# Two-block kernel: x1 in finer parts, routing of block 1 later, and products without a reader ahead of block 1's attention

### What does this kernel compute?

```python
x = x + L0_attn(xn) + L0_ffn(xn)     # linear attention, 4 heads; 8 experts, top 2
xn = _layernorm(x)
x = x + L1_attn(xn, ...) + L1_ffn(xn, ...)

# L1_attn: 16 heads of 64, two null keys, q and k normalised by head, distance bias, causal
q = _l2norm(q) * q_scale
k = _l2norm(k) * k_scale
sim = einsum('bhid,bhjd->bhij', q, k) * 8 + dist * slopes
out = einsum('bhij,bhjd->bhid', softmax(where(causal, -max, sim)), v) @ w_out

# L1_ffn: softmax of the router's logits, two of four groups, then two of the experts
act = silu(gate) * up * combine
out = einsum('tei,ehi->th', act, w2_weight)
```

### What was edited?

- **Products ahead of the front.** `keep_awake(n)` issues n products of 128 x 512 from `wqk_h` into the bank `b_gate`, whose result is not read. 56 of them come after the small transpose and before the first turned rows, and three behind each projection at a step below 0 (six projections).
- **x1 in parts.** `x1(b)` had four parts in one step, every second step; now the first addition, the second addition, and the statistics come in three successive steps, a batch every three steps. Gathers are issued every three steps. POOL's waits for their landing are gone; DVE waits for it as before.
- **Groups.** Batches 2 and 3 have variances, roots and `rho` of their own at steps 7 to 10, batches 4 to 7 at steps 19 to 22; before, batches 2 to 7 had them together at steps 12 to 15.
- **`ON_DVE`** loses batch 1: its multiplication by `rn` is POOL's.
- **Later routing.** The router's inputs stand at steps up to 26 instead of 19, `ROUTE0` is 28 instead of 21, `SCATTER0` 38 instead of 31, the split of the weights 38 to 47 instead of 20 to 32, and the first expert tile is at step 55 instead of 49. By the same rule the last tile is at step 107, the gathers start at step 114 and the last addition is at step 130.

```diff
-        TILE0 = 3 * STEPS + 1
+        TILE0 = 3 * STEPS + 7
...
-        ON_DVE = (0, 1, 3)
+        ON_DVE = (0, 3)
...
-        LOGITS_AT = [2, 6, 16, 17, 17, 18, 18, 19]
-        SPLIT_AT = [20, 24, 28, 32]
-        ROUTE0 = STEPS + 5
-        SCATTER0 = 2 * STEPS - 1
+        LOGITS_AT = [2, 6, 13, 15, 23, 24, 25, 26]
+        SPLIT_AT = [38, 41, 44, 47]
+        ROUTE0 = 2 * STEPS - 4
+        SCATTER0 = 2 * STEPS + 6
...
+        GROUP_ENDS = (0, 1, 2, 4, B)
...
-            return slice(*((0, T), (T, 2 * T), (2 * T, TILES))[g])
+            return slice(T * GROUP_ENDS[g], T * GROUP_ENDS[g + 1])
...
-            def rows_landed(b):
-                pool.wait_ge(rows_taken[b % 2], 16 * 2 * T * (b // 2 + 1))
...
                 if s == -STEPS:
                     take_rows(0)
-                    rows_landed(0)
                     row_roots(0)
                     take_rows(1)
-                    rows_landed(1)
                 if s == -4:
                     row_roots(1)
-                if s % 2 == 0 and 0 <= s < 2 * (B - 2):
-                    take_rows(s // 2 + 2)
-                    rows_landed(s // 2 + 2)
-                if s == 13:
+                if s % 3 == 0 and 0 <= s < 3 * (B - 2):
+                    take_rows(s // 3 + 2)
+                if s == 8:
                     row_roots(2)
+                if s == 20:
+                    row_roots(3)
...
-            def x1(b):
+            def x1(b, parts=range(3)):
...
-                for c in range(2):
+                for c in [c for c in range(2) if c in parts]:
...
-                for t in range(T):
-                    ins = nc.vector.bn_stats(rowst[:, T * b + t], mine[:, t])
-                ins.then_inc(x1_stats, 1)
...
+                if 2 in parts:
+                    for t in range(T):
+                        ins = nc.vector.bn_stats(rowst[:, T * b + t], mine[:, t])
+                    ins.then_inc(x1_stats, 1)
...
-                if s % 2 == 0 and 2 <= s < 2 * (B - 1):
-                    x1(s // 2 + 1)
-                if s == 12:
-                    x1_variances(2)
-                if s == 15:
-                    x1_rhos(2)
-                    x1_normal(2)
-                if 16 <= s < 19:
-                    for b in range(2 * s - 29, min(2 * s - 27, B)):
-                        x1_normal(b)
+                if 2 <= s < 3 * (B - 2) + 2:
+                    x1((s - 2) // 3 + 2, [(s - 2) % 3])
+                if s in (7, 19):
+                    x1_variances(2 if s == 7 else 3)
+                if s in (10, 22):
+                    x1_rhos(2 if s == 10 else 3)
+                if s in (11, 13):
+                    x1_normal(2 + (s > 11))
+                if 22 <= s < 26:
+                    x1_normal(s - 18)
...
+            def keep_awake(n):
+
+                for _ in range(n):
+                    nc.tensor.matmul(b_gate, wqk_h[:, 0:P], wqk_h[:, 0:512], start=True, stop=True)
+
+            pe.wait_ge(pair_dve["hid"], PAIRS)
+            pe.wait_ge(wqk_lo, 2)
+            keep_awake(56)
+
             def front(s):
...
                     project_qk(b_front, t, w * HD1 + g * 512).then_inc(pe_proj, 1)
+                    if s < 0:
+                        keep_awake(3)
```

More of the change, by code:

```diff
@@ L1081, in x1 @@
                     dve.wait_ge(x1_set if c else x1_first, b + 1)
-                for t in range(T):
-                    ins = nc.vector.bn_stats(rowst[:, T * b + t], mine[:, t])
-                ins.then_inc(x1_stats, 1)
-                dve.wait_ge(x1_stats, b + 1)
-                for t in range(T):
-                    ins = nc.vector.bn_aggr(rowmv[:, T * b + t], rowst[:, T * b + t])
-                ins.then_inc(x1_aggr, 1)
+                if 2 in parts:
+                    for t in range(T):
+                        ins = nc.vector.bn_stats(rowst[:, T * b + t], mine[:, t])
+                    ins.then_inc(x1_stats, 1)
+                    dve.wait_ge(x1_stats, b + 1)
+                    for t in range(T):
+                        ins = nc.vector.bn_aggr(rowmv[:, T * b + t], rowst[:, T * b + t])
+                    ins.then_inc(x1_aggr, 1)
             def x1_variances(g):
                 tiles = group_tiles(g)
-                dve.wait_ge(x1_aggr, (1, 2, B)[g])
+                dve.wait_ge(x1_aggr, GROUP_ENDS[g + 1])
                 for i, (a, c) in enumerate(((1.0, LN_EPS), (1.0 + LN_EPS, LN_EPS * LN_EPS))):
```

### Where does the old version spend its time?

How to read it: one execution, slowest core, us unless ns; L and a number is a source line. 1 busy time by engine, 2 the same in 40 slices (tenths; PEclk the granted TensorE clock), 3 DMA queues, 4 the chain that set the end, 5 groups by cost and what they waited for, 6 DMA issues and landing times.

```text
span 727.1 us, 13187 instructions
## 1 busy us (share of the span) xinstructions
PE 614.8 (85%) x3695; PEld 476.6 (66%) x3695; DVE 416.1 (57%) x1517; ACT 436.6 (60%) x1197; POOL 309.8 (43%) x265
## 2 busy tenths in 40 slices
PE   2467499906888889999699999999999999998897
PEld 2456388803566667667577677777777777776666
DVE  7546265525566544897446665565655655656563
ACT  1745466604655535678557777677777777776452
POOL 3477700036665421338883233233222222388810
PEclk9999699965678865999979999999999999999699
DMA  9611223240111000101110010001001100012100
GB/s 334 218 48 43 73 77 92 59 144 14 31 30 29 1 1 0 33 31 34 33 41 27 9 30 24 16 23 30 23 16 30 30 17 15 20 37 59 51 23 8
DMA packets 33076, 33.75 MB, mean 46 GB/s; under 512 B 4512, under 2 KB 28992, under 8 KB 32240
## 3 DMA queue, kind: packets, MB, share of 16 engines
q1 hardware_dynamic: 28912, 24.52, 10.7%
q0 software_dynamic: 4096, 8.40, 4.1%
HBM read 19.85 MB, written 13.04 MB: 45 GB/s over the span
## 4 chain that ended last, share of the span: by engine, by line
PE 61%; DVE 14%; POOL 11%; issue 7%; DMA 4%; ACT 2%; SPq 0%; DVEq 0%; POOLq 0%; ACTq 0%
PE b_upB L1639 9%; PE b_last L1654 8%; PE b_upB L1626 4%; PE b_last L1522 4%; POOL sorted_rows L471 4%; PE b_rest L1703 4%; PE b_rest L1497 3%; POOL rn L525 3%; PE b_rest L1465 3%; PE b_upA L1342 2%; PE b_last L1342 2%; DMA taken<-expert_rows,pos 2%; PE b_upA L1573 2%; POOL taken L569 2%; PE b_rest L1674 2%
## 5 line engine op out<-in xcount | busy, mean ns | idle before, releaser
L525 POOL TENSOR_TENSOR rn<-ss,halves 128x8 f32<-128x8 f32 x64 | 110.6, 1728 | 247.0 <-DVE ss L1224 234.9
L799 ACT ACTIVATE prb<-prb,mneg 128x130 f32<-128x130 f32 (+1 forms) x256 | 115.2, 451 | 123.2 <-DVE mneg L1286 122.3
L1286 DVE CUSTOM_DVE_ANT_0 prb<-b_upB,bias 128x130 f32<-128x130 f32 (+1 forms) x256 | 84.1, 357 | 166.2 <-PE b_upB L1639 165.4
L1639 PE MATMUL b_upB<-qkT 64*128 64x258 f32 (+1 forms) x512 | 101.9, 401 | 18.0 <-DVE pnT L1296 17.9
L1654 PEld LDWEIGHTS b_last<-v,prT 128*128 128x128 f32 x768 | 107.2, 203 | 12.6 <-DVE qs_all L1272 5.5
L1654 PE MATMUL b_last<-v,prT 128*128 128x64 f32 x768 | 107.5, 279 | 3.6 <-DVE qs_all L1272 3.6
L1639 PEld LDWEIGHTS b_upB<-qkT 64*128 64x128 f32 x512 | 51.4, 200 | 48.8 <-issue 24.6
L471 POOL DMA_INDIRECT sorted_rows<-xf_all,pos x64 | 66.8, 1043 | 31.1 <-issue 17.9
L1703 PE MATMUL b_rest<-cst,prb 128*128 128x128 f32 x384 | 66.7, 284 | 0.3 <-issue 0.3
L808 ACT ACTIVATE prT<-b_rest 128x512 f32<-128x512 f32 (+1 forms) x128 | 61.4, 479 | 9.2 <-PE b_rest L1703 8.5
L1703 PEld LDWEIGHTS b_rest<-cst,prb 128*128 128x128 f32 x384 | 50.1, 157 | 21.3 <-issue 20.8
(11 more groups left out here) (279 smaller groups left out, 1270.2 us busy)
## 6 DMA issues: line engine op xcount, KB each, us to landing
moe_buf<-sorted_rows SPq DMA_DIRECT2D x20, 128.0 KB, 2.7
expert_rows<-moe_buf SPq DMA_DIRECT2D x20, 128.0 KB, 1.8
moe_buf<-sorted_rows SPq DMA_DIRECT2D x39, 64.0 KB, 1.9
expert_rows<-moe_buf SPq DMA_DIRECT2D x39, 64.0 KB, 1.5
sorted_rows<-v SPq DMA_DIRECT2D x2, 1024.0 KB, 6.8
bias<-w_up SPq DMA_DIRECT2D x1, 2048.0 KB, 13.3
down<-w_dn SPq DMA_DIRECT2D x2, 1024.0 KB, 9.2
moe_buf<-w_up SPq DMA_DIRECT2D x4, 512.0 KB, 4.1
```

The costliest lines, as they stand in the source:

```text
L525: nc.gpsimd.tensor_tensor(rn[hs], ss[hs], halves[:], ALU.pow).then_inc(pool_root, 1)
L799: nc.scalar.activation(prb[k % 3][:, i, 0:n], prb[k % 3][:, i, 0:n], ACT.Exp, scale=-1.0, bias=mneg[:, qt, h:h + 1], accum_out=lsum[:, qt, ...
L1286: nc.vector.tensor_tensor_reduce(prb[k % 3][:, i, 0:n], b_sim[i][:, 0:n], bias[:, h, KEYS - n:KEYS], 1.0, FMAX, ALU.add, ALU.min, mneg[:, ...
L1639: nc.tensor.matmul(b_sim[i][:, 0:n], qT[ch, hp, toks], kT[ch, hp, 0:n], start=True, stop=True).then_inc(pe_sim, 1)
```

### How long did it take before?

| what | us |
|---|---|
| median of 3 runs | 728.78 |
| lowest and highest | 723.15, 731.78 |
| the profiled execution | 728.96 |
| its span | 727.1 |
| PE busy | 614.8 (85%) |
| ACT busy | 436.6 (60%) |
| DVE busy | 416.1 (57%) |
| POOL busy | 309.8 (43%) |
| mean granted TensorE clock | 0.904 |

### What was expected?

PE was taken as the bound from batch 3 on, starved before that, in batch 0 by POOL. Gains of 2 + 27 + 5 - 4 + 4 = 34 us from the 727.1 span, plus 1.9 around it, gave 695 us, range 682 to 714.

### What happened to the run time?

The kernel now needs 5.0% less time.

The changed kernel takes 696.78 us (median of 4 runs, 686.93 to 700.18), the kernel before beside it 727.16 us (4 runs, 723.15 to 731.78). The ratio is 0.9496, with a 95% interval of 0.9361 to 0.9632; it leaves out two of the changed kernel's four runs (699.10 and 700.18 us) as disturbed, and the medians alone give 0.958. The forecast was 695 us, with a range of 682 to 714. The profiled execution took 694.46 us, its span is 692.6, so it can be set against the 728.96 and 727.1 of before.

What follows compares the result with a forecast made beforehand.

Steps and rivals of the forecast that it cites:

- 2 us gained: Start, before step 0: the extra products let step 0 begin at about 181 instead of 183.
- part 2: Batches 0 and 1: finer x1 and no wait of POOL for landings, 27 us gained.
- Batches 0 and 1 ... 118 against 145.3, 27 us gained: Steps 0 to 31: 107.1 us of work plus 11 for x1, routing and jitter; bounds 36 and 8.
- part 3: Batch 2 onward: routing and scatter six or seven steps later, credited with 5, minus 4 and plus 4 us.
- Batch 2 ... 5 us gained: Batch 2: scatters moved beside batch 3's rn, batch 2 at 55.5 us.
- Minus 4: Batches 3 to 6: six tiles leave batch 3, 10 us, and return at steps 100 to 107; 4 us lost net.
- Plus 4: Batch 7: late gathers move to steps 114 to 128, past its front; 4 us gained.
- rival d: End: the stall moves there, gathers in lock step end 18 us late; 713, or 720 to 724; chance 0.05.
- c: Start to late stretch: PE never starved, batches 0 and 1 gain 34; 684 us; chance 0.12.
- a: Start: the products do not hold the clock, the front runs at half as before; 698 us; chance 0.12.
- b: Batches 0 and 1: DVE takes POOL's place, PE still waits, half of the 27 is had; 708 us; chance 0.18.
- e: Batches 0 and 1: half clock throughout, slower at 766 us; chance 0.03.

Runs made afterwards that it cites:

- a4_none: The changed kernel without any of the products whose result is not read (no 56, no three behind each projection): 692.60 us, 0.9590 of the kernel before.
- b5_route: The kernel before with only the router's inputs spread and routing, scatter, split and expert tiles moved later: 712.50 us against 722.75, ratio 0.9882.
- c2_mod4: The changed kernel with the routing parts of steps 28 to 38 put at steps not divisible by four: 691.76 us, 0.9587 of the kernel before.
- c1_odd: The changed kernel with the late gathers and their additions one step earlier: 693.79 us against 720.33 for the kernel before, ratio 0.9613.
- c3_all: The changed kernel with 68 + 6 products, later x1 of batches 2 to 7, moved routing parts, earlier late gathers: 685.21 us, 0.9502 of before.

### Why the prediction came out right

**"56 products ... hide behind the gather", the fall near 164, back near 171, step 0 at 181:** right to about half a microsecond (160.1, 163.7, 170.5, 180.4). The front gains 2.2 us (19.3 to 17.1), just the sum that I gave, but by the threes: the 56 alone gain 0.2 at most. **"2 us gained"** was wrong as a term of the whole: I had POOL's gather in the sum of part 2 but not as the next thing late once step 0 comes earlier. At the start of batch 1 a4_none, without any product, is 0.4 us ahead.

**"Batches 0 and 1 ... 118 against 145.3, 27 us gained":** they took 108.4, so 37 gained, just past my bound of 36. The base of 107.1 was right to 1.3 us; the term that was mis-sized is the 11 us "for x1, routing and jitter". And the gain had another source than the paragraph said. I gave it to POOL's wait and the finer x1; b5_route shows that 20 of the 37 are the routing's, which part 3 credited only with what lies behind batch 1. "What starves PE in batch 0 is POOL" holds in part: its landing wait alone gave 3.7 us there. The row that told it was in front of me: 32.8 us at 0.53 for five steps, where I wrote that PE's waits take its clock, and I did not ask which change ends them.

**"Batch 2 ... 5 us gained":** 1.7. The scatters beside rn no longer stall steps 41 and 42 (17.5 us before, 8.2 after), but PE now waits 1.69 us at the end of step 33 for DVE, which has the routing's parts there, and the clock falls behind it (steps 33 and 34 take 4.1 + 7.9 us, before 2.9 + 4.7); c2_mod4, with the parts elsewhere, gets 4.7 of the 5.

**"Minus 4" for tiles:** 6.2 - 1.0 - 11.5 = -6.3. The 1.7 us for a tile was right: batch 6 takes 69.6 to 69.8 us in eight kernels with these tiles, 10.2 to 10.4 more than before for six of them. In the changed kernel's profile it takes 1.3 more, with a PE wait of 1.12 us for DVE at step 101, and batch 4 takes 1.2 more with its clock at half from 419.7 to 423.1; such stalls are what the term left out. Tile 0 did not wait (PE's longest wait at step 55 is 1.64 us, for DVE).

**"Plus 4" late:** it was -0.5. The step that failed is "the late gathers move ... past the front of batch 7" as the cure of steps 116 to 121: step 118 takes 7.9 us before and after. And rival d's mechanism took 3.0 us at the end: the last gather is issued until 680.9, and the changed kernel's DVE and PE, in order of time, show what follows:

```profile
683.76 1.26 DVE L1254 SCALAR_TENSOR_TENSOR acc_all<-taken,half_share,acc_all 128x128 f32<-128x128 f32 x4 [0.97 <-DMA taken<-expert_rows,pos]
...
685.30 0.69 DVE L1271 TENSOR_TENSOR qs_all<-b_last,rl 128x512 f32<-128x512 f32 x1
```

```profile
686.05 1.12 PE L1684 MATMUL b_rest<-cst,qs_all 128*128 128x128 f32 x4 [2.66 <-DVE qs_all L1271]
```

DVE waits 0.97 us in its queue for the gather, adds for 1.26, and only then writes the rows of the last turn, for which PE has waited 2.66 us; with the gathers one step earlier the end takes 13.0 us in c1_odd and c3_all.

Of the rivals, c's claim that PE is hardly starved came true for batches 0 and 1, d's for the end; a, b and e did not. The time was right because 10 us too little in one term met 10 us too much in three others (3.3 in batch 2, 2.3 for the tiles, 4.5 late). That they cancelled was luck. Of the signs that I had named, three failed (steps 0 to 31 in 115 to 122 us, batch 2 under 57, no wait over 2 us near step 118: 108.4, 59.2 and 2.42), and one of the signs of being wrong came (DVE's wait on `taken`, 0.97 us).

GpSimd's contention, weighed from the Trainium skill's "GPSIMD Engine Reference" ("8. Key points"), cost x1 next to nothing in the changed kernel's trace, but only because its additions hardly meet POOL's multiplication there (two begin up to 0.3 us before one and keep their 0.34 us, and that multiplication takes 1.23 instead of 1.04). Where they do meet in other kernels, the addition is held up; the last section has the numbers.
